# A four-layer cross-attention and feed-forward kernel: the feed-forward fronts unrolled, with layer norm split between VectorE and ScalarE

### What does this kernel compute?

```python
def _layernorm(x, axis=-1, eps=1e-05):
    m = jnp.mean(x, axis=axis, keepdims=True)
    v = jnp.var(x, axis=axis, keepdims=True)
    return (x - m) / jnp.sqrt(v + eps)
...
logits = xt @ wg                       # x is (32, 128, 128): 4096 tokens of 128 features, 8 experts
scores = jax.nn.softmax(logits, axis=-1)
topv, topi = jax.lax.top_k(scores, K)  # layers 0 and 1: K = 2; layer 2: argmax; layer 3: no router
...
x = x + _L0_xattn_ref(_layernorm(x, axis=-1), ctx_768, ...)
x = x + _L0_ffn_ref(_layernorm(x, axis=-1), ...)
x = x + _L1_xattn_ref(_layernorm(x, axis=-1), ctx_768, ...)
x = x + _L1_ffn_ref(_layernorm(x, axis=-1), ...)
x = x + _L2_xattn_ref(_layernorm(x, axis=-1), ctx_768, ...)
x = x + _L2_ffn_ref(_layernorm(x, axis=-1), ...)
x = x + _L3_xattn_ref(ctx_768, _layernorm(x, axis=-1), mask, ...)
x = x + _L3_ffn_ref(_layernorm(x, axis=-1), ...)
```

### What does the change do?

Each tile has one normalised form that is kept, and one turned form. In the sorted layers (0 and 2) the normalised tiles are written straight into `xall` and turned from there; in layers 1 and 3 the turned tiles are copied straight into `xall`, and the logits are multiplied from there. ScalarE's second copy is gone. Of each group of 4 tiles, VectorE normalises two and ScalarE two, as `x * rstd + (-mean * rstd)`; GpSimd makes that shift in two more small operations per group. The statistics of a group now wait for the shift of the group two before, and the loops are written out.

```diff
--- before.py
+++ after.py
@@ -151,6 +151,8 @@
 
         self.q_raw, self.q_root = self.q_ps, self.k_sb
 
+        self.front_product, self.front_shift, self.front_xn = self.tot, self.shift, self.probs
+
         self.y_ps = sem("y_ps")
         self.added = sem("added")
         self.x = sem("x")
@@ -218,6 +220,7 @@
         rstd = sb("rstd", [P, 2, G])
         mhalf = sb("mhalf", [P, NB])
         epss = sb("epss", [P, G])
+        shifts = sb("shifts", [P, 2, 2])
         top = sb("top", [P, 16])
         tot = sb("tot", [P, 16])
         rec = sb("rec", [P, 16])
@@ -1372,86 +1375,107 @@
 
         xn2 = qkn[:, :, :].rearrange("p u (g d) -> p u g d", g=G)
 
+        def plain_tile(f, n, i):
+
+            if f.sorted:
+                return xall[:, (n * G + i) * D:(n * G + i + 1) * D]
+            return xn2[:, n % 2, i, :]
+
+        def turned_group(f, n):
+
+            if f.sorted:
+                return xnT[:, n % 2, :]
+            return xall[:, n * G * P:(n + 1) * G * P]
+
         def front_pe(pe, f):
             s = f.s
 
-            def turn(n, u):
+            def turn(n):
                 pe.wait_ge(s.xn, n + 1)
+                pe.wait_ge(s.front_xn, n + 1)
                 at_least(pe, s.xt_sb, n - 1)
                 for i in range(G):
-                    ins = pe.transpose(bank[7 * u][:, i * P:(i + 1) * P], xn2[:, u, i, :], ident[:, :])
+                    ins = pe.transpose(bank[7 * (n % 2)][:, i * P:(i + 1) * P], plain_tile(f, n, i), ident[:, :])
                 ins.then_inc(s.xt_ps, 1)
 
-            turn(0, 0)
-
-            def front(n, u):
-                if within(n, 0, NG - 1):
-                    turn(n + 1, 1 - u)
+            turn(0)
+            for n in range(NG):
+                if n + 1 < NG:
+                    turn(n + 1)
                 if f.ranks:
                     pe.wait_ge(s.xt_sb, n + 1)
                     at_least(pe, s.lg, n - 1)
                     for i in range(G):
-                        ins = pe.matmul(bank[1 + u][:, i * NE:(i + 1) * NE], xnT[:, u, i * P:(i + 1) * P],
+                        ins = pe.matmul(bank[1 + n % 2][:, i * NE:(i + 1) * NE], turned_group(f, n)[:, i * P:(i + 1) * P],
                                         wr[:, f.layer, :], start=True, stop=True)
                     ins.then_inc(s.l_ps, 1)
 
-            steps(pe, front, NG, 2, 2)
-
         def front_act(act, f):
             s = f.s
 
-            def front(n, u):
+            def apply(n):
+
+                act.wait_ge(s.front_shift, n + 1)
+                if not f.sorted:
+                    at_least(act, s.xt_ps, n - 1)
+                for i in (2, 3):
+                    ins = nc.scalar.activation(plain_tile(f, n, i), X[:, n * G + i, :], ACT.Identity,
+                                               bias=shifts[:, n % 2, i - 2:i - 1], scale=rstd[:, n % 2, i:i + 1])
+                ins.then_inc(s.front_xn, 1)
+
+            apply(0)
+            for n in range(NG):
+                if n + 1 < NG:
+                    apply(n + 1)
                 act.wait_ge(s.xt_ps, n + 1)
-                if not f.sorted:
-                    nc.scalar.copy(xall[:, ds(n * G * P, G * P)], bank[7 * u][:, :]).then_inc(s.xall, 1)
-                if f.ranks:
+                if f.sorted:
                     at_least(act, s.l_ps, n - 1)
-                nc.scalar.copy(xnT[:, u, :], bank[7 * u][:, :]).then_inc(s.xt_sb, 1)
-                if f.sorted:
-                    act.wait_ge(s.xn, n + 1)
-                    nc.scalar.copy(tokens[:, ds(n * G, G), :], xn2[:, u, :, :]).then_inc(s.xall, 1)
-
-            steps(act, front, NG, 2, 2)
+                nc.scalar.copy(turned_group(f, n), bank[7 * (n % 2)][:, :]).then_inc(s.xt_sb, 1)
             if f.ranks:
                 act.wait_ge(s.gate_step, 2)
                 nc.scalar.activation(ga[:, :, :], gc[:, :, :], ACT.Exp).then_inc(s.ex, 1)
 
         def front_pool(pool, f):
-            steps(pool, lambda n, u: ln_rstd(pool, f.s, n, u, G), NG, 2, 2)
+            s = f.s
+            for n in range(NG):
+                u = n % 2
+                at_least(pool, s.front_xn, n - 1)
+                ln_rstd(pool, s, n, u, G)
+                pool.wait_ge(s.rstd, n + 1)
+                pool.tensor_tensor(shifts[:, u, :], mv[:, u, 2:4, 0], rstd[:, u, 2:4], ALU.mult).then_inc(s.front_product, 1)
+                pool.wait_ge(s.front_product, n + 1)
+                pool.tensor_scalar(shifts[:, u, :], shifts[:, u, :], -1.0, None, ALU.mult).then_inc(s.front_shift, 1)
 
         def front_dve(dve, f):
             s = f.s
 
-            def apply(n, u):
+            def apply(n):
                 dve.wait_ge(s.rstd, n + 1)
-                at_least(dve, s.xt_ps, n - 1)
-                if f.sorted:
-                    at_least(dve, s.xall, n - 1)
-                for i in range(G):
-                    ins = dve.tensor_scalar(xn2[:, u, i, :], tile(n * G + i), mv[:, u, i, 0:1],
-                                            rstd[:, u, i:i + 1], ALU.subtract, ALU.mult)
+                if not f.sorted:
+                    at_least(dve, s.xt_ps, n - 1)
+                for i in (0, 1):
+                    ins = dve.tensor_scalar(plain_tile(f, n, i), X[:, n * G + i, :], mv[:, n % 2, i, 0:1],
+                                            rstd[:, n % 2, i:i + 1], ALU.subtract, ALU.mult)
                 ins.then_inc(s.xn, 1)
 
             ln_stats(dve, s, 0, 0, G)
             ln_stats(dve, s, 1, 1, G)
-            apply(0, 0)
-
-            def front(n, u):
-                if within(n, 0, NG - 2):
-                    ln_stats(dve, s, n + 2, u, G)
-                if within(n, 0, NG - 1):
-                    apply(n + 1, 1 - u)
-                if f.ranks and within(n, 1, NG + 1):
+            apply(0)
+            for n in range(NG + 1):
+                if n + 2 < NG:
+                    dve.wait_ge(s.front_shift, n + 1)
+                    ln_stats(dve, s, n + 2, n % 2, G)
+                if n + 1 < NG:
+                    apply(n + 1)
+                if f.ranks and n:
                     dve.wait_ge(s.l_ps, n)
-                    dst = lg[:, ds((n - 1) * G, G), :]
-                    src = bank[2 - u][:, 0:G * NE].rearrange("p (g e) -> p g e", g=G)
+                    dst = lg[:, (n - 1) * G:n * G, :]
+                    src = bank[2 - n % 2][:, 0:G * NE].rearrange("p (g e) -> p g e", g=G)
                     if f.layer == 2:
                         dve.tensor_tensor(dst, src, rb[:, :].unsqueeze(1).to_broadcast([P, G, NE]), ALU.add)\
                            .then_inc(s.lg, 1)
                     else:
                         dve.tensor_copy(dst, src).then_inc(s.lg, 1)
-
-            steps(dve, front, NG + 1, 2, 3)
 
         def chunk_at(f, g, c):
 
@@ -1517,7 +1541,7 @@
                 pe.wait_ge(s.bb, NG)
             elif f.ranks:
                 pe.wait_ge(s.lg, NG)
-            pe.wait_ge(s.xall, NG)
+            pe.wait_ge(s.xt_sb, NG)
             pe.sem_inc(s.y_ps, 2)
 
             def expert(e, p, i):
@@ -1708,7 +1732,8 @@
                 pool.iota(iota_i[:, 104:112], [[CAP, NE]], base=0, channel_multiplier=0).then_inc(s.counts, 1)
 
             pool.wait_ge(s.gate_step, SLOTTED[f.layer])
-            pool.wait_ge(s.xall, NG)
+            pool.wait_ge(s.xn, NG)
+            pool.wait_ge(s.front_xn, NG)
             pool.wait_ge(const.slots, 16 * FILLS)
             for k in range(f.ranks):
                 for b in range(NB):
@@ -1930,7 +1955,6 @@
         def sorted0_dve(dve, f):
             s = f.s
             sorted_front_dve(dve, f)
-            dve.wait_ge(s.xall, NG)
             ctx3_dve(dve)
 
             def step(m, j):
```

### What did one profiled run look like?

How to read it: one execution, slowest core, us unless ns; L and a number is a source line. 1 busy time by engine, 2 the same in 40 slices (tenths; PEclk the granted TensorE clock), 3 DMA queues, 4 the chain that set the end, 5 groups by cost and what they waited for, 6 DMA issues and landing times.

```text
span 1583.0 us, 26595 instructions
## 1 busy us (share of the span) xinstructions
PE 1295.2 (82%) x7807; PEld 1034.2 (65%) x7808; DVE 876.6 (55%) x2484; ACT 710.1 (45%) x1693; POOL 400.1 (25%) x585
## 2 busy tenths in 40 slices
PE   7999957539979999999986999877229994777488
PEld 6999854327768999999975666566106662656355
DVE  3888866501006777777776366677302324776443
ACT  4666622214426666666652244343003332777331
POOL 1111224730005333333301000022240005675200
PEclk9999956569999999999995699896559996999689
DMA  7200010313310000000003000000031110000001
GB/s 187 109 0 0 1 41 27 115 62 94 113 54 23 13 14 12 12 13 12 12 21 146 1 10 10 0 1 24 18 105 39 40 40 22 17 14 7 0 14 40
DMA packets 56615, 58.60 MB, mean 37 GB/s; under 512 B 12673, under 2 KB 46513, under 8 KB 55409
## 3 DMA queue, kind: packets, MB, share of 16 engines
q1 hardware_dynamic: 50411, 45.26, 9.5%
q0 software_dynamic: 6144, 12.60, 2.7%
HBM read 35.98 MB, written 21.86 MB: 37 GB/s over the span
## 4 chain that ended last, share of the span: by engine, by line
PE 46%; issue 14%; DVE 9%; POOL 5%; ACT 3%; DVEq 1%; DMA 1%; POOLq 1%; ACTq 0%; SPq 0%
PE banks L378 9%; PE banks L486 4%; PE banks L1537 4%; PE banks L501 4%; PE banks L1994 4%; PE banks L1545 3%; POOL slots_x L1716 3%; PE banks L527 2%; PE banks L513 2%; PE banks L2012 2%; DVE sb_X L2125 2%; PE banks L1394 1%; PE banks L2004 1%; PE banks L1511 1%; DVE sb_bnst L312 1%
## 5 line engine op out<-in xcount | busy, mean ns | idle before, releaser
L378 PE MATMUL banks<-sb_ctxT,sb_fold 96*128 (+1 forms) x1536 | 250.3, 299 | 9.6 <-POOLq L288 9.0
L378 PEld LDWEIGHTS banks<-sb_ctxT,sb_fold 96*128 96x128 f32 x1536 | 217.0, 194 | 10.7 <-POOLq L288 9.2
L486 PE MATMUL banks<-sb_work 128*128 128x128 f32 x960 | 136.0, 278 | 2.0 <-issue 1.8
L320 POOL TENSOR_TENSOR sb_ve<-sb_mv,sb_epss 128x1 f32<-128x1 f32 (+1 forms) x104 | 20.7, 199 | 446.4 <-DVE sb_mv L315 446.4
L582 ACT COPY sb_work<-banks 128x256 f32<-128x256 f32 (+1 forms) x160 | 78.2, 489 | 106.2 <-PE banks L513 103.5
L486 PEld LDWEIGHTS banks<-sb_work 128*128 128x128 f32 x960 | 119.9, 191 | 4.8 <-issue 2.1
L1545 PEld LDWEIGHTS banks<-sb_w,sb_hid 128*128 128x128 f32 x704 | 88.7, 192 | 42.2 <-issue 25.9
L1716 POOL DMA_INDIRECT slots_x<-sb_xall,sb_raw x96 | 92.6, 964 | 83.5 <-DVE sb_raw L1791 29.4
L1537 PE MATMUL banks<-sb_xall,sb_w 128*128 (+1 forms) x224 | 110.1, 610 | 2.1 <-DVE sb_X L2098 1.2
L2125 DVE SCALAR_TENSOR_TENSOR sb_X<-banks,sb_gates,sb_X 128x128 f32 (+1 forms) x256 | 82.4, 349 | 45.5 <-PE banks L1545 29.2
L679 DVE TENSOR_REDUCE sb_top<-banks 128x6 f32<-128x462 f32 (+1 forms) x160 | 85.7, 536 | 37.5 <-PE banks L501 36.2
(11 more groups left out here) (253 smaller groups left out, 2723.2 us busy)
## 6 DMA issues: line engine op xcount, KB each, us to landing
slots_x<-sb_w SPq DMA_DIRECT2D x4, 1024.0 KB, 14.2
sb_w<-in_L_w SPq DMA_DIRECT2D x16, 256.0 KB, 3.0
sb_score<-slots_x SPq DMA_DIRECT2D x16, 256.0 KB, 2.7
slots_y<-sb_silu SPq DMA_DIRECT2D x16, 256.0 KB, 2.3
sb_raw<-in_L_w SPq DMA_DIRECT2D x1, 4096.0 KB, 14.6
sb_score<-slots_x SPq DMA_DIRECT2D x39, 64.0 KB, 1.8
slots_y<-sb_silu SPq DMA_DIRECT2D x39, 64.0 KB, 1.5
sb_fold<-in_L_w SPq DMA_DIRECT2D x1, 2048.0 KB, 19.3
```

What stands on the lines that cost most here:

```text
L378: ins = pe.matmul(dst[:, 2 * i * S2:2 * (i + 1) * S2], fold_w[:, (h + i) * P:(h + i + 1) * P], ctxT[:, ds(first_seq * S2, 2 * S2)], start= ...
L486: ins = pe.matmul(bank[7][:, 0:D], probsT[:, i * P:(i + 1) * P], vals[:, i * P:(i + 1) * P], start=(i == 0), stop=(i == a.wide // P - 1))
```

### What were the times without the change?

| what | value |
|---|---|
| median of 3 runs | 1588.29 us (1585.36 to 1591.39) |
| the profiled execution | 1585.09 us |
| its span in the profile | 1583.0 us, 26595 instructions |
| mean granted TensorE clock | 0.868 |
| PE busy | 1295.2 us (82%) |
| PE weight load busy | 1034.2 us (65%) |
| VectorE busy | 876.6 us (55%) |
| ScalarE busy | 710.1 us (45%) |
| GpSimd busy | 400.1 us (25%) |

### Did it help?

Change in run time: -0.44%.

The changed kernel took 1581.88 us (median of 5 runs, 1579.08 to 1583.84) beside 1589.8 us for the kernel before on the same footing (5 runs). The ratio is 0.9956 with a 95% interval of 0.9936 to 0.9975: 0.44% faster, about 7 us (the two medians lie 7.9 us apart). The forecast was 1578 us, inside a range of 1570 to 1587 us that holds the measured time; its likeliest outcome, faster by over 0.5%, was missed narrowly.

The account below looks back on a forecast made before the run. TensorE at 1.2 GHz was to bound the three fronts with logits, GpSimd layer 3's; 7.8 us from the three plus about 2 us from layer 3 made 10 us, giving 1578 us, range 1570 to 1587.

Parts of the forecast that it names:

- its likeliest outcome: Whole kernel: faster by over 0.5%, chance 0.62; within 0.5% had 0.32, slower 0.06.
- the path, the limit and the pace: Four fronts: each whole on the path; TensorE limits those with logits at 2.45 us per group, GpSimd layer 3 at 1.9.
- the sum: Four fronts: 2.6 us per front with logits, 7.8 us for three, plus about 2 us in layer 3, making 10 us.
- The rival that the longer chain with two-deep buffers would pace a group near 3 us: Fronts: each loses 2 us and the kernel takes 1594 us; slower had chance 0.06.
- The other, that TensorE would be granted 2.4 GHz in the fronts: Fronts: VectorE and GpSimd then pace them near 2.0 us per group, kernel about 1570 us; no separate chance given.
- layer 3: Front without logits: pace falls from VectorE's about 2.1 us per group to GpSimd's 1.9 us, gaining about 2 us.
- the 20.8 us of a front with logits: Group 1's turning to the last logits: 20.8 us, 2.8 us per turning with its tail, falling to 18.9 us.
- what freed TensorE: Fronts: two of VectorE's four tiles move, about half of 1.09 us per group; VectorE falls from 2.42 to about 1.9 us.
- the front's head: Start of each front with logits: group 1 ready some 0.7 us sooner, part of 2.6 us per front.
- about even at 8.83 us per front: ScalarE in a front: loses one copy and gains two tiles, staying about even at 8.83 us for 8 groups.

### Why was the prediction right, and where it was not?

**The main cause.** The change makes the four feed-forward fronts shorter, 104.21 to 96.31 us in the profiled executions, and touches no other work on the path. The total fell by 0.44%, about 7 us. In the three fronts with logits TensorE became the limit: its turnings (each transposes a group's four tiles) start every 2.45 us without a wait, where before they alternated between 2.47 us and 3.0 to 3.4 us. When TensorE was given only half of the logits, a front's part from the second turning on fell from 19.29 to 15.78 us, which shows that limit. In layer 3, without logits, GpSimd's four operations per group became the limit at 1.85 us.

**Right: the path, the limit and the pace.** The prediction said that each front lies whole on the path, that TensorE would set 2.45 us per group in layers 0 to 2 and GpSimd 1.9 us in layer 3. Measured were 2.45 us in layers 0 and 1, with one pitch of 2.59 us in layer 2, and 1.85 us. VectorE's work fell to 15.22 us in layer 0's front, the forecast 1.9 us per group. From the second turning to its end each front with logits gave 1.6 to 1.7 us, where the sum had 1.9 us. The rival that the longer chain with two-deep buffers would pace a group near 3 us did not come about, but stood near: with half of the logits taken away the chain held the pace at 2.12 us. The other, that TensorE would be granted 2.4 GHz in the fronts, did not come about either: the clock stayed at 0.50 in all four.

**Right in size, wrong in its working: layer 3.** The prediction put its gain at about 2 us; it was 2.50 us. But its own figures, 2.1 us per group before and 1.9 us after over 7 groups, give only 1.4 us. The 2.1 us had come from dividing 14.70 us by 7, though they hold six pitches of 2.26 us on average and a tail of 1.15 us; the mean pitch fell from 2.26 to 1.85 us. In the same way the 20.8 us of a front with logits make 2.7 us per turning once the 1.7 us of the last logits are set aside, and 3.0 us with them, where the prediction said 2.8 us; its sum does not use this.

**Wrong in part: what freed TensorE.** The prediction put the long pitches down to VectorE's four tiles alone. Two things made them, and each could be measured. The loops' turns were not in its sum. With only the loops written out, the fronts took 100.84 us, 3.4 us less than before, at pitches of 2.47 and 2.74 us; with the change kept but VectorE normalising all four tiles they took 101.23 us, 4.9 us more than with the split. With VectorE's and ScalarE's loops put back into the changed kernel they took 99.69 us, 3.4 us more. So writing out is worth about 3.4 us without the split, and as much with it for these two engines alone; the split is worth about 4.5 to 4.9 us, half of that in layer 3 (21.66 to 19.35 us). The removal of the second copies shortened no front while VectorE normalised all four tiles; beside the split it was not tried. These shares rest on the fronts in one trace of each kernel; the totals' intervals, 0.9956 to 0.9980 for the loops alone and 0.9936 to 0.9975 for all, overlap.

**Mis-sized: the front's head.** The sum had the second group ready 0.7 us sooner. From the first statistics to the second turning it took 6.30, 6.27 and 6.25 us in layers 0 to 2 after 6.65, 6.29 and 6.42 us before: 0.35, 0.02 and 0.17 us. The first turning even came later, at 212.83 us after statistics at 208.24 us (4.59 us, before 4.08 us), since ScalarE starts only after GpSimd's two extra operations and then takes 0.88 us for its two tiles. So each front with logits gave 1.6 to 2.1 us instead of 2.6 us, and the fronts 7.9 us instead of 10: the head, put at 0.7 us for each of three fronts, fell short by 1.6 us in all, which is most of what was missing.

**Mis-sized: ScalarE.** It was to stay about even at 8.83 us per front and rose to 10.89 us in layer 0's. That this cost nothing beyond the head is argued from its small share of the front, and no run tries it. The group of its two tiles in layer 0's front (busy time, mean ns of one, idle time before):

```profile
L1422 ACT ACTIVATE sb_xall<-sb_X,sb_shifts,sb_rstd 128x128 f32<-128x128 f32 x16 | 7.0, 485 | 17.1 <-POOL sb_shifts L1447 17.1
```

One tile takes 485 ns. The Trainium skill, "ScalarE: Activation LUTs", section "What ACT_TABLE_LOAD costs", gives 186 ns plus 0.833 ns per element for such an instruction and about 93 ns for each pointer operand; for 128 elements and two pointers that makes an estimate of 479 ns, and the trace agrees with it.

**Where the rest of the gain went.** The spans of the two profiled executions differ by only 1.4 us, not by 7.9: 6.5 us were lost between the fronts, where the work is the same. 3.78 us lie ahead of the first front, which started at 208.24 instead of 204.46 us (at 204.68 to 205.80 us in the other four traces). The first matmuls of the attention on TensorE, in the kernel before and then in the changed one, both in the timeline:

```profile
18.09 3.35 PE L378 MATMUL banks<-sb_ctxT,sb_fold 96*128 96x154 f32 x21
```

```profile
18.22 5.85 PE L381 MATMUL banks<-sb_ctxT,sb_fold 96*128 96x154 f32 x22
```

The record of the granted clock begins with the full clock at 19.0 us of the span in one execution and at 29.0 us in the other, and between 19 and 20 us TensorE did 10 matmuls in the first and 5 in the second. All this lies ahead of anything that the change touches; in the other four traces the record begins between 20.3 and 21.5 us. So this part varies from execution to execution. The Trainium skill, "TensorE: Matmul & The Clock Gate", section "What's actually happening", says that how many matmuls run slow at a kernel's start varies from run to run; these two rows agree.

A smaller part is not chance of the start. After layer 3's front the granted clock rose at 1517.4 us before and at 1517.2 us after, though the front ended 2.6 us sooner (windows of the kernel before, then of the changed one):

```profile
1514.24:1517.40 3.16, 3.16 (x4) 1.48 (x5) 0.00 (x0) 0.19 (x1) 0.00 (x0) 0.50 0.00 0
1517.40:1525.40 8.00, 8.00 (x20) 3.48 (x19) 2.75 (x5) 4.16 (x6) 0.00 (x0) 1.00 0.01 3
```

```profile
1511.63:1517.20 5.57, 5.57 (x7) 2.47 (x8) 0.00 (x0) 1.74 (x2) 0.00 (x0) 0.50 0.00 0
1517.20:1525.20 8.00, 8.00 (x22) 3.67 (x22) 3.46 (x5) 2.75 (x6) 0.00 (x0) 1.00 0.00 0
```

The expert that came 2.6 us sooner ran 5.57 instead of 3.16 us at 1.2 GHz. Half of those 2.4 us, about 1.2 us, was given back, and the stretch behind the front is indeed 69.97 us long instead of 68.76. In the six traces of this study the clock rose here 24.8 to 25.2 us after the front's first statistics, whatever the front's length. The stretch behind the front took 68.76 to 68.93 us in the three whose front took 21.66 us or more, and 69.86 to 70.17 us in the three whose front took 19.94 us or less. Thus 7.9 us of shorter fronts less these 1.2 us leave 6.7 us, an estimate near the 7 us of the timed runs. Between the fronts of layers 2 and 3 another 2.0 us were lost (380.32 after 378.30 us), around the start of layer 2's experts, where the changed kernel has 3.4 us at half the clock (1186.1 to 1189.5 us) and the kernel before rose at 1186.3 us. Such a stretch at half the clock stands in four of the six traces, with the loops alone written out too, where the part between these fronts took 379.37 to 380.32 us. The kernel before and the one with two engines' loops put back lack it and took 378.30 and 377.71 us. So it is not the split's, and what decides it stays open.

### What carries over to other kernels?

Where two engines run nose to nose, look at single pitches and not at their mean: here two long pitches of seven told of the loop's turns, and the mean had hidden them behind VectorE's tiles. Work that is moved to an idle engine lengthens the chain of its group; count the slack of that chain, and take no engine's wait for slack before its next result is followed to its use: VectorE waited 0.47 us per group and was still only 0.07 us early. An effect of a few us in a kernel whose clock varies by as much is better read in its own stage than in the total.

### What did the runs show of the hardware?

TensorE was busy for 19.02 of 19.29 us in layer 0's changed front, and its granted clock stayed at 0.50, 1.2 GHz, throughout; so it did in all four fronts:

```profile
214.54:233.83 19.29, 19.02 (x92) 18.93 (x92) 9.75 (x57) 8.99 (x20) 9.40 (x26) 0.50 0.01 2
```

The Trainium skill, "TensorE: Matmul & The Clock Gate", section "What's actually happening", says that "activity releases the throttle". Here it did not within the front, and the measurement decides: the work ran at 1.2 GHz to its end. GpSimd takes 0.20 to 0.22 us for most operations on 128x2 or 128x4 elements (up to 0.31 us in layer 0's front) and 1.03 us for the power on 128x4. VectorE stood idle for 0.34 us at a loop's turn in the kernel before, and for 0.54 us at a loop's entry in the kernel with its loops put back.
